# A decoder layer on eight cores: the first step's projections from weights as they were loaded

## The diff under test

Step 0's keys and queries and batch 0's values are made by plain fp32 matmuls, from the weights as loaded and from an unsplit copy of x (`xnt_plain`); that copy is split afterwards, in one piece. Each weight piece is loaded into the home of its low part, so no load waits for a stage buffer, and each piece has its own semaphores. The low parts of wq0 and wv are made on GpSimd in turns 1 and 2, and those of wo0 to wo3 in turns 3 to 6 (before: wo0 ahead of turn 0, wo1 to wo3 in turns 3 to 5). At the start there are 8 warming matmuls instead of 3, after the transposes 1 instead of 2, and after the key none instead of 1. The loads of x for batches 1 to 3 are issued later. A bank that ScalarE alone emptied no longer counts in `proj_free` (`freed`).

```diff
-WARM_START, WARM_NORMED, WARM_KEY = 3, 2, 1
+WARM_START, WARM_NORMED = 8, 1
...
+        xnt_plain = sb(ctx, "xnt_plain", [P, CC, T], F32)
...
+        plain = ExitStack()
+        proj_raw = sb(plain, "proj_raw", [P, len(PROJ), 1024], F32)
+        plain.close()
         proj_lo = sb(ctx, "proj_lo", [P, len(PROJ), 1024], F32R)
...
@@ sync
-                    if split_no[name] >= STAGES:
-
-                        sp.wait_ge(weight_lo, split_no[name] - STAGES + 1)
...
-                    sp.dma_start(stage[:, split_no[name] % STAGES, :], src).then_inc(piece_loaded[n], 16)
+                    sp.dma_start(w_raw(name), src).then_inc(piece_loaded[piece_no[name]], 16)
@@ tensor
+                def plain_proj(kind, t, bank):
+
+                    name = {"K": "wk", "V": "wv", "Q": "wq0"}[kind]
+                    w = w_raw(name).rearrange("p (a n) -> p a n", a=CC)
+                    pe.wait_ge(plain_ready, TPB)
+                    pe.wait_ge(piece_loaded[piece_no[name]], 16)
+                    if kind == "V":
+                        for cc in range(CC):
+                            last = nc.tensor.matmul(bank, xnt_plain[:, cc, t * P:(t + 1) * P], w[:, cc, :],
+                                                    start=cc == 0, stop=cc == CC - 1)
+                    else:
+                        for j in range(1 if kind == "K" else 2):
+                            ds = slice((2 * t + j) * D, (2 * t + j + 1) * D)
+                            for cc in range(CC):
+                                last = nc.tensor.matmul(bank[:, j * T:(j + 1) * T], w[:, cc, ds], xnt_plain[:, cc, :],
+                                                        start=cc == 0, stop=cc == CC - 1)
+                    last.then_inc(proj_full, 1)
...
-                    wait(pe, proj_free, u - 1)
+                    wait(pe, proj_free, freed(u - 2))
+                    if kind in "KQV" and which == 0:
+                        plain_proj(kind, t, bank)
+                        return
@@ scalar
-                split_piece("wq0")
+                act.wait_ge(plain_ready, TPB)
+                nc.scalar.activation(xnt_hi[:], xnt_plain[:], ACT.Copy).then_inc(first_high, 1)
                 key(0)
+                split_piece("wq1")
                 query(0, 0)
-                split_piece("wq1")
                 query(0, 1)
                 key(1)
-                split_piece("wv")
...
-                split_piece("wo0")
...
                     if turn == 3:
-                        split_piece("wo1")
+                        split_piece("wo0")
+                    if turn == 5:
+                        split_piece("wo2")
...
                     if turn == 4:
-                        split_piece("wo2")
+                        split_piece("wo1")
+                    if turn == 2:
+                        split_piece("wv")
+                    if turn == 1:
+                        split_piece("wq0")
...
-                    if turn == 5:
+                    if turn == 6:
                         split_piece("wo3")
@@ vector
+                dve.wait_ge(first_high, 1)
+                lower(xnt_lo[:], xnt_plain[:], xnt_hi[:]).then_inc(first_low, 1)
+
+                dve.wait_ge(proj_full, unit_no[("K", 0, 0)] + 1)
                 lower_piece("wk")
-                normed(0, 0)
-                normed(0, 1)
-                lower_piece("wq0")
                 key(0)
                 query(0, 0)
                 rotate_key(0)
+                query(0, 1)
                 lower_piece("wq1")
-                query(0, 1)
                 key(1)
                 rotate_query(0, 0)
-                lower_piece("wv")
@@ gpsimd
-                lower_piece("wo0")
...
                     normalise(turn, 0)
+                    if turn == 6:
+                        lower_piece("wo3")
                     if turn == 5:
-                        lower_piece("wo3")
+                        lower_piece("wo2")
                     if turn == 4:
-                        lower_piece("wo2")
+                        lower_piece("wo1")
+                    if turn == 2:
+                        lower_piece("wv")
+                    if turn == 1:
+                        lower_piece("wq0")
                     if turn == 0:
                         lower_piece("wq3")
                     if turn >= 1:
                         query_low(turn + 1, 1)
                     if turn == 3:
-                        lower_piece("wo1")
+                        lower_piece("wo0")
```

More of the change, by code:

```diff
@@ L32 @@
 CHUNK_W = 2 * PART + CB * C
-STAGES = 2
 EARLY_CHUNKS = 2
@@ L45 @@
 ROUND_TO_4_BITS = 1.5 * 2.0 ** 20
-DVE_PIECES = 5
 CTX_AFTER = 9
-WARM_START, WARM_NORMED, WARM_KEY = 3, 2, 1
+WARM_START, WARM_NORMED = 8, 1
 WARM_ROWS, WARM_ROUND, WARM_CROSS, WARM_THIRD, WARM_ROUTER = 8, 8, 2, 8, 3
@@ L103, in bass_decoder_layer @@
     unit_no = {u: n for n, u in enumerate(projection_units())}
-    act_no = {u: n for n, u in enumerate([u for u in projection_units() if u[0] != "A"])}
+    act_no = {u: n for n, u in enumerate([u for u in projection_units() if u[0] != "A" and u[:2] != ("X", 0)])}
     PROJ = ["wk", "wq0", "wv", "wq1", "wq2", "wq3"]
@@ L109, in bass_decoder_layer @@
     piece_no = {name: n for n, name in enumerate(PIECES)}
-    split_order = ["wk", "wq0", "wq1", "wv", "wq2", "wo0", "wq3", "wo1", "wo2", "wo3"]
-    split_no = {name: n for n, name in enumerate(split_order)}
     GATE, UP, DOWN = 0, 1, 2
@@ L172, in bass_decoder_layer @@
         ctx = ExitStack()
-        stage = sb(ctx, "stage", [P, STAGES, 1024], F32)
         ctx_raw = sb(ctx, "ctx_raw", [P, B, CC * C], F32)
         ctx_tmp = sb(ctx, "ctx_tmp", [P, CC * C], F32)
+        xnt_plain = sb(ctx, "xnt_plain", [P, CC, T], F32)
         ctx.close()
@@ L196, in bass_decoder_layer @@
         out_hi = sb(ctx, "out_hi", [P, len(OUTS), 1024], F32R)
+        plain = ExitStack()
+        out_raw = sb(plain, "out_raw", [P, len(OUTS), 1024], F32)
+        plain.close()
         out_lo = sb(ctx, "out_lo", [P, len(OUTS), 1024], F32R)
@@ L298, in bass_decoder_layer @@
         xn_ready = sem("xn_ready")
-        weight_hi = sem("weight_hi")
-        weight_lo = sem("weight_lo")
+        plain_ready = sem("plain_ready")
+        first_high = sem("first_high")
+        first_low = sem("first_low")
+        piece_high = [sem(f"piece_high{n}") for n in range(len(PIECES))]
+        piece_low = [sem(f"piece_low{n}") for n in range(len(PIECES))]
         proj_full = sem("proj_full")
@@ L389, in w_flat, with freed, w_raw @@
             return (proj_hi, proj_lo)[part][:, PROJ.index(name), :]
+        def freed(u):
+            return u + 1 - TPB
+        def w_raw(name):
+            return out_raw[:, OUTS.index(name), :] if name[1] == "o" else proj_raw[:, PROJ.index(name), :]
         def high_chunk(c):
@@ L422, in load_piece @@
                 def load_piece(name):
-                    n = piece_no[name]
-                    if split_no[name] >= STAGES:
-                        sp.wait_ge(weight_lo, split_no[name] - STAGES + 1)
                     src = {"q": wq_in, "k": wk_in, "v": wv_in, "o": wo_in}[name[1]]
                     src = src.rearrange("p g n -> g p n")[int(name[2]) if len(name) > 2 else 0]
-                    sp.dma_start(stage[:, split_no[name] % STAGES, :], src).then_inc(piece_loaded[n], 16)
+                    sp.dma_start(w_raw(name), src).then_inc(piece_loaded[piece_no[name]], 16)
                 def load_x(b):
@@ L444, in _ @@
                     sp.dma_start(dst[:], src).then_inc(tables_loaded, 16)
[L445 to L448, removed]
+                load_piece("wq1")
+                load_piece("wv")
+                load_x(1)
+                load_piece("wq2")
+                load_piece("wq3")
                 sp.dma_start(ctx_raw[:], ctx_in).then_inc(ctx_loaded, 16)
@@ L452, in _ @@
                     sp.dma_start(dst[:], src).then_inc(late_loaded, 16)
-                for name in split_order[4:]:
+                for name in OUTS:
                     load_piece(name)
-                sp.wait_ge(weight_lo, len(PIECES))
+                for b in range(2, B):
+                    load_x(b)
                 sp.wait_ge(ctx_rounded, 1)
@@ L498, in proj @@
                     name = {"K": "wk", "V": "wv"}.get(kind, f"wq{which % HK}")
-                    pe.wait_ge(proj_free, unit_no[("X", b, TPB - 1)] + 1)
-                    pe.wait_ge(weight_lo, split_no[name] + 1)
+                    if b == 0:
+                        pe.wait_ge(first_low, 1)
+                    else:
+                        pe.wait_ge(proj_free, freed(unit_no[("X", b, TPB - 1)]))
+                    pe.wait_ge(piece_low[piece_no[name]], 1)
                     wh, wl = w_piece(name, 0), w_piece(name, 1)
@@ L553, in values @@
                     pe.wait_ge(pt_lo_done, 3 * s + (1 if blk == 0 else 3))
-                    pe.wait_ge(proj_free, unit_no[("V", b, TPB - 1)] + 1)
```

(32 more changed lines are left out.)

## What the kernel has to compute

```python
x = x + attn(layernorm(x))         # x: (4, 256, 256), here one sequence of 256 per batch
#   q, k, v = x @ wq, x @ wk, x @ wv; rope(q), rope(k)
#   scores within the block of 128 and the one before; softmax; @ v; @ wo
x = x + fp8(layernorm(x)) @ fp8(ctx)
x = x + experts(layernorm(x))      # top 4 of 32, weights gate, up, down
```

## Baseline

| what | value |
|---|---|
| median of 3 runs | 290.42 us (288.99 to 302.24) |
| the profiled execution's own time | 289.99 us |
| its span, slowest core | 288.2 us |
| PE / DVE / ACT / POOL busy | 92% / 83% / 75% / 67% |
| spans of the cores | 282.9 to 288.2 us |

### Profiler output for the unedited kernel

How to read it: one execution, slowest core, us unless ns; L and a number is a source line. 1 busy time by engine, 2 the same in 40 slices (tenths; PEclk the granted TensorE clock), 3 DMA queues, 4 the chain that set the end, 5 groups by cost and what they waited for, 6 DMA issues and landing times.

```text
span 288.2 us, 5672 instructions; the slowest of 8 cores (282.9 to 288.2 us)
## 1 busy us (share of the span) xinstructions
PE 263.9 (92%) x1831; PEld 241.0 (84%) x1831; DVE 240.0 (83%) x650; ACT 216.2 (75%) x558; POOL 192.7 (67%) x160
## 2 busy tenths in 40 slices
PE   5678688799999999999989999999999999799896
PEld 2468488698998999999979999999999888489895
DVE  0649978999989899899999997989998666656973
ACT  1367779999999989697869887897969774547421
POOL 0038659956699895577888674768568878139930
PEclk9687979999999999999999999999999999979999
DMA  6866312000020000000008000000084000930000
GB/s 134 286 223 187 84 64 73 2 0 3 1 76 0 0 2 1 2 1 2 0 13 318 0 3 0 3 0 2 0 294 202 0 2 6 339 148 0 0 3 19
DMA packets 4781, 17.99 MB, mean 62 GB/s; under 512 B 912, under 2 KB 1808, under 8 KB 3600
## 3 DMA queue, kind: packets, MB, share of 16 engines
q1 hardware_dynamic: 4752, 17.63, 18.5%
HBM read 17.50 MB, written 0.13 MB: 61 GB/s over the span
## 4 chain that ended last, share of the span: by engine, by line
PE 66%; DVE 15%; ACT 8%; DMA 5%; issue 4%; POOL 0%; DVEq 0%; ACTq 0%; POOLq 0%
PE proj_ps L478 17%; PE acc_ps L478 13%; PE o_ps L478 10%; PE score_ps L478 6%; PE pt_ps L544 5%; PE score_ps L531 3%; PE up_ps L478 3%; PE acc L478 3%; DMA raw_end<-expert_in 3%; PE gate_ps L478 2%; DVE q_rot L1045 2%; ACT probs L827 2%; DMA x_res<-x_in 2%; DVE q_rot L1028 2%; DVE low_middle L414 2%
## 5 line engine op out<-in xcount | busy, mean ns | idle before, releaser
L827 ACT ACTIVATE probs<-probs,row_max 128x128 f32<-128x128 f32 (+1 forms) x128 | 57.2, 451 | 7.7 <-DVE row_max L1064 6.9
L1472 POOL TENSOR_TENSOR probs<-probs,row_inv 128x512 f32<-128x512 f32 (+1 forms) x32 | 47.9, 1499 | 9.0 <-DVE row_inv L1087 9.0
L478 PE MATMUL proj_ps<-xnt_hi,proj_hi 128*128 128x256 f32 x160 | 49.5, 309 | 4.3 <-DVE q_rot L1028 2.3
L1445 POOL TENSOR_TENSOR swap<-swap,sin_sb 128x512 f32<-128x512 f32 x32 | 46.3, 1446 | 10.0 <-ACT swap L787 9.9
L478 PE MATMUL proj_ps<-xnt_hi,proj_lo 128*128 128x256 f32 x160 | 46.9, 293 | 0.0
L478 PE MATMUL proj_ps<-xnt_lo,proj_hi 128*128 128x256 f32 x160 | 46.8, 293 | 0.0
L1045 DVE TENSOR_TENSOR q_rot<-q_rot,swap 128x512 f32<-128x512 f32 x32 | 40.2, 1255 | 0.1
L478 PEld LDWEIGHTS proj_ps<-xnt_hi,proj_hi 128*128 128x128 f32 x160 | 32.4, 203 | 6.0 <-DVE q_rot L1028 2.7
L478 PE MATMUL acc_ps<-out_hi,o_hi 128*128 128x256 f32 x120 | 33.8, 282 | 0.0
L1441 POOL TENSOR_TENSOR swap<-swap,sin_sb 128x256 f32<-128x256 f32 x16 | 13.1, 821 | 30.6 <-ACT swap L787 30.6
L478 PE MATMUL acc_ps<-out_lo,o_hi 128*128 128x256 f32 x120 | 33.6, 280 | 0.0
(11 more groups left out here) (236 smaller groups left out, 825.4 us busy)
## 6 DMA issues: line engine op xcount, KB each, us to landing
raw_middle<-expert_in SPq DMA_DIRECT2D x3, 1152.0 KB, 10.2
raw_end<-expert_in SPq DMA_DIRECT2D x3, 1152.0 KB, 10.2
raw_early<-expert_in SPq DMA_DIRECT2D x2, 1152.0 KB, 8.5
stage<-wq_in SPq DMA_DIRECT2D x4, 512.0 KB, 4.7
stage<-wo_in SPq DMA_DIRECT2D x4, 512.0 KB, 3.9
x_res<-x_in SPq DMA_DIRECT2D x4, 256.0 KB, 6.6
ctx_raw<-ctx_in SPq DMA_DIRECT2D x1, 1024.0 KB, 8.9
stage<-wk_in SPq DMA_DIRECT2D x1, 512.0 KB, 7.6
```

The source lines that it names most:

```text
L478: last = nc.tensor.matmul(dst, a, b_, start=start and n == 0, stop=stop and n == 2, skip_group_check=skip)
L827: last = nc.scalar.activation(p, p, ACT.Exp, bias=row_max[:, s % 2, h, blk:blk + 1], scale=-1.0, accum_out=row_sum[:, s % 2, h, blk:blk + 1])
L1445: nc.gpsimd.tensor_tensor(v, v, sin_sb[:].unsqueeze(1).to_broadcast([P, 2, T]), ALU.mult).then_inc(rope_sin, 1)
L1472: nc.gpsimd.tensor_tensor(p, p, inv, ALU.mult).then_inc(prob_norm, 1)
```

## Measured

Change in run time: +7.5%.

The changed kernel is slower: 310.76 us (309.98 to 311.58), against 290.0 us for the kernel before beside it; ratio 1.0751, 95% interval 1.0707 to 1.0795. The profiled execution has a span of 309.8 us on its slowest core, 305.3 to 309.8 us over the cores.

The account below looks back on a forecast made before the run. VectorE was taken to be full from 25 us, TensorE to set the pace in steady turns. Waits of 8 to 13 us, less 2 absorbed, left 6 to 11 lost against 4 to 5 won: 293.5 us, range 285.5 to 300.5.

Parts of the forecast that it names:

- output weights that come too late: Turns 4 to 7: TensorE waits for output weights' low parts, about 4.5 us for wo0, 1 to 2 us each for wo1 to wo3.
- catch up: Waits for wo1 to wo3: in-order queues gain while TensorE waits, so each 2.40 us split costs only 1 to 2 us.
- the win at the start: Start: less splitting on VectorE and first products at full clock bring the first score, at 26.72 us before, 4 to 5 us earlier.
- the late splits of wq0 and wv: Turns 1 and 2: wv just ahead of turn 3's values, wq0 ahead of query low parts; up to 2 us each.
- The idle time of TensorE: Steady turns: TensorE busy 47.54 of 50 us, so about 2 us of the waits fall into time already idle.

## Looking back

### Why the prediction was wrong

The prediction said about 3.5 us slower: 4 to 5 us won at the start, against 6 to 11 us of waits for weights whose splits were moved too late. The direction was right, and so was the cause that it put first, output weights that come too late. The kernel became 20.8 us slower. Two steps of the sum failed, the "catch up" behind the later waits and the win at the start; a term, the clock, was missing; and the late splits of wq0 and wv were priced too low. The sum itself has a slip as well: its terms add up to as much as 14.5 us of waits where it says 13, too little to matter here.

**The main cause.** The low parts of wo0 to wo3 are made by GpSimd in turns 3 to 6, each behind the first normalisation of that turn, and TensorE's next turn needs them near its beginning. TensorE waits 4.46, 3.43, 3.65 and 2.56 us for them, 14.1 us in all. Moved to these places in the old kernel alone, the splits cost 15.8 us (305.83 against 290.0); moved back in the changed kernel alone, they return 15.8 us (294.95 against 310.76). Both figures are net of the 2.0 to 2.6 us by which the start is shorter without wo0's split.

**The step that failed: "I take 1 to 2 us, since the in-order queues catch up".** The prediction expected the other engines to use the first wait to get ahead, so that later waits shrink. For wo0 it read 4.5 us from the rows, and 4.46 was measured. For wo1 to wo3 it cut the 2.40 us split to 1 to 2 us; 3.43, 3.65 and 2.56 were measured, more than the split itself. Nothing catches up. The busy time of each engine in the wait of turn 4 and in the stretch behind it (columns: us, then TensorE, its weight loads, VectorE, ScalarE, GpSimd, then the granted clock) shows why:

```profile
80.00:84.50 4.50, 0.04 (x2) 0.03 (x1) 4.50 (x15) 3.05 (x9) 4.16 (x4) 1.00 0.00 0
84.50:90.00 5.50, 5.50 (x31) 5.32 (x32) 0.47 (x1) 0.16 (x1) 3.47 (x2) 0.69 0.00 0
```

While TensorE waits, VectorE and ScalarE finish what they have; when it resumes, they have almost nothing (0.47 and 0.16 of 5.5 us), because their next inputs, the transposes, values and scores, stand behind the 24 output products in TensorE's in-order list. So the turn becomes one ring: output projection, scores, maxima, exponentials, normalisation, split, the next output projection. Before, the ring had slack, since the split served the turn after the next. Now the split is in it, and the times from one turn's first normalisation to the next, from turn 3 to 4 and from 4 to 5, are 18.2 and 17.8 us instead of 12.0 and 11.7. The idle time of TensorE that the prediction let absorb 2 us absorbed none: from turn 3 to turn 7 these times grew by 6.2, 6.1, 4.4 and 2.9 us, 19.5 in all before rounding (medians of the cores), 5.4 us more than the waits.

**The missing term: the clock.** Behind three of the four waits the granted clock was at its lower level for part of the stretch (0.69 over 84.5 to 90 us, in the row above), and the 24 products of the output projection took 4.62, 4.57 and 5.49 us. Behind the fourth wait the clock stayed full on the profiled core and they took 3.10; without a wait, in the kernel before, they took 2.83. With idle products that add zeros put into the four waits, which shorten nothing for GpSimd, 4 to 5 us came back (305.91 against 310.76 us; 16.6 against 20.8 us above the kernel before beside each). The Trainium skill's page "TensorE: Matmul & The Clock Gate", section "What's actually happening", names two states of the clock: 1.2 GHz after idle time and 2.4 GHz when busy. The rows agree on the fall behind the waits of 4.46, 3.43 and 3.65 us, and behind that of 2.56 us it did not come. A wait of TensorE is therefore to be priced with the slow products that may follow it, here about a third more (4.9 on 14.1 us).

**wq0 and wv.** The prediction gave them up to 2 us each, for the waits alone. TensorE did wait 2.1 us for wv, and 1.6 us where the low part of the queries stands behind wq0's split (0.7 before). But the time from turn 1's normalisation to turn 2's grew by 1.7 us, and from turn 2's to turn 3's by 4.5 us (medians of the cores). The clock has a part in this too: behind these two waits it was 0.83 from 50 to 56 us and 0.75 from 68 to 74 us, where the kernel before had 1.00. With the output splits put back and wq0 and wv split one turn earlier, the kernel came to 291.63 us, 3.3 us less than with the output splits put back alone.

**The start.** Forecast was a first score 4 to 5 us earlier, by a shorter way to the first key and a full clock for it. On the profiled core it came 0.8 us earlier, as the median of the cores not at all (24.65 us against 24.53). The key did come earlier: its product started at 11.04 us instead of 12.84, and from 10 to 15 us the granted clock was 1.00 instead of 0.50. But the first score also waits, in TensorE's list, for step 1's queries, and these need wq1: ScalarE waited 1.37 us for its load, VectorE made its low part at 18.84 us, TensorE sat idle for 2.30 us, and its 24 products then ran with a granted clock of 0.50 (20 to 25 us). The step counted the time taken off the key's path, and not the path of step 1's queries, which is the later one. By turn 0's normalisation 3.5 us are won (medians of the cores, one execution each), but the old kernel with nothing but the late output splits wins 2.6 us there, and the changed kernel with the output splits put back gives up 2.0. So most of it is wo0's split leaving the start, not the plain products, and that the 3.5 us lie near the forecast is luck. This change pays for it in turn 4, where wo0 is then missing. What the plain products, the loads and the warming each bring was not tested apart.

The kernel with the output splits put back and wq0 and wv a turn earlier still stands 0.7% above the kernel before. It is ahead by only 0.5 us at turn 0 (39.6 against 40.1 us), and its turns 0 to 2 are longer (12.7 and 12.4 against 10.6 and 10.9 us). A wait of 2.0 us for wq3 is seen there, since wq3's split now stands behind wq0's on GpSimd. Whether that is the whole reason was not tested.

### What to carry to other kernels

When preparatory work moves later in a software pipeline, look at what releases the engine it stands behind: if that release depends on the very consumer that needs the work, the two close a ring, and the full length of the work, with whatever stands ahead of it, is added to every round. Do not discount such a wait because other queues could catch up; look at whether their next inputs come from the engine that waits. And add to the wait's price that the clock may be slower behind it.

### What the runs showed of the hardware

The same subtraction of 128x1024 took 1.21 to 1.22 us on VectorE in the kernel before and once 1.69 in the changed one, and 2.35 to 2.42 us on GpSimd in both. The Trainium skill's "GPSIMD Engine Reference", section "Engine selection", puts two-input elementwise work on GpSimd at about half VectorE's speed; the rows agree, and this is the size of the piece that the ring took in.

The clock did not follow the length of a wait alone: behind the wait of 2.30 us at the start the granted clock was 0.50, behind that of 2.56 us in turn 7 it stayed at 1.00 (24 products in 3.10 us). Nor did it follow how busy TensorE had been just before. In the old kernel with the late output splits, the wait in turn 7 was 2.52 us and the 24 products behind it took 4.62 us. In the 5 us up to the end of that wait TensorE was busy for 2.48 us; in the changed kernel, where the clock stayed, it was busy for 2.44. Of the changed kernel's eight cores, seven kept the clock there and one did not (4.63 us). What decides between the two is open.
